# Second layer's attention by heads: order of ScalarE's copies and exponentials, and the product in four chunks from unit 4 on

### Which function is being tuned?

```python
b, s, _ = x.shape                                  # 4, 1024, 128
q = (x @ Wq).reshape(b, s, 16, 64)
k = (x @ Wk).reshape(b, s, 16, 64)
v = (x @ Wv).reshape(b, s, 16, 64)
scores = (1.0 / 8.0) * jnp.einsum('bqhd,bkhd->bhqk', q, k)
causal = jnp.triu(jnp.ones((s, s), dtype=x.dtype), k=1)
scores = scores - 50.0 * causal
attn = jax.nn.softmax(scores, axis=-1)
out = jnp.einsum('bhqk,bkhd->bqhd', attn, v).reshape(b, s, 16 * 64)
return out @ Wr
```

### What does the change do?

On TensorE the product of job J-1 runs in four chunks of four steps at units 4 to 7, where it ran in chunks of 3, 3, 3, 3 and 4 steps at units 3 to 7; its waits move with it. On ScalarE both halves of q are copied after the exponential of unit 1, where the second half came after that of unit 2; v is copied ahead of the exponential of unit 3, where it came after; the product is copied out ahead of the exponential of unit 7, where it came at the start of the next job.

```diff
-                        if w == 3 and job(J - 1):
+                        if w == 4 and job(J - 1):
                             if job(J + 1):
                                 pe.wait_ge(whole_done, 3 * (J + 1) + 3)
                                 pe.wait_ge(v_done, J + 2)
...
-                        if w >= 3 and job(J - 1):
-                            product(J - 1, range(3 * (w - 3), 3 * (w - 2) + w // 7))
+                        if w >= 4 and job(J - 1):
+                            product(J - 1, range(4 * (w - 4), 4 * (w - 3)))
...
-                        if w == 0 and job(J - 2):
-                            take_out(J - 2)
                         if w == 3 and job(J + 1):
                             split(J + 1, 2)
+                            values(J + 1)
+                        if w == 7 and job(J - 1):
+                            take_out(J - 1)
                         if job(J):
                             exps(J, w)
                         if w == 0 and job(J - 2):
                             take_output(J - 2)
-                        if w in (1, 2) and job(J + 1):
-                            split(J + 1, w - 1)
-                        if w == 3 and job(J + 1):
-                            values(J + 1)
+                        if w == 1 and job(J + 1):
+                            split(J + 1, 0)
+                            split(J + 1, 1)
```

### Where does the old version spend its time?

How to read it: one execution, slowest core, us unless ns; L and a number is a source line. 1 busy time by engine, 2 the same in 40 slices (tenths; PEclk the granted TensorE clock), 3 DMA queues, 4 the chain that set the end, 5 groups by cost and what they waited for, 6 DMA issues and landing times. The chain is left out here.

```text
span 4198.7 us, 91227 instructions
## 1 busy us (share of the span) xinstructions
PE 3466.3 (83%) x35156; PEld 2269.3 (54%) x35156; DVE 2847.5 (68%) x6676; ACT 2084.2 (50%) x4255; POOL 1290.6 (31%) x856
## 2 busy tenths in 40 slices
PE   6799999699958888888888888888668887588877
PEld 3455555378835555555555555555446663366652
DVE  4577777255557666766676667666668885588866
ACT  2255555333335555555555555555446663366643
POOL 0000000010012333233323332233268882388850
PEclk8699999689979999999999999999889998799988
DMA  3100000100011111111111111111100000000000
GB/s 128 54 21 22 24 24 9 37 1 0 0 42 42 37 44 44 42 38 42 44 43 39 40 44 44 39 40 44 28 18 1 1 0 5 23 1 1 0 6 20
DMA packets 314923, 118.81 MB, mean 28 GB/s; under 512 B 290499, under 2 KB 303947, under 8 KB 313868
## 3 DMA queue, kind: packets, MB, share of 16 engines
q1 hardware_dynamic: 314556, 113.84, 10.6%
HBM read 36.10 MB, written 10.53 MB: 11 GB/s over the span
## 5 line engine op out<-in xcount | busy, mean ns | idle before, releaser
L990 DVE CUSTOM_DVE_ANT_0 ps<-ps,a_later 128x1024 f32<-128x1024 f32 x512 | 630.5, 1232 | 572.9 <-PE ps L906 572.4
L1020 ACT ACTIVATE a_probs<-ps,a_row_min 128x1024 f32<-128x1024 f32 x512 | 571.2, 1116 | 803.5 <-DVE a_row_min L990 803.5
L942 PE MATMUL ps<-a_probs,a_v_all 32*64 32x256 f32 x16384 | 602.2, 426 | 206.9 <-issue 205.8
L996 DVE STREAM_TRANSPOSE a_probs<-a_probs 128x1024 f32<-128x1024 f32 x512 | 635.0, 1240 | 0.3 <-ACT a_probs L1020 0.2
L942 PEld LDWEIGHTS ps<-a_probs,a_v_all 32*64 32x64 f32 x16384 | 374.8, 146 | 396.4 <-issue 339.4
L871 POOL TENSOR_TENSOR a_q_part<-a_whole,a_q_part 128x512 fp32r<-128x512 f32 x128 | 162.7, 1271 | 1218.2 <-ACT a_whole L1029 1218.2
L906 PE MATMUL ps<-a_k_part,a_q_part 64*128 64x512 f32 x3072 | 523.1, 448 | 7.8 <-ACT a_probs L1020 7.3
L730 ACT ACTIVATE a_probs_T<-ps 128x512 f32<-128x512 f32 x576 | 312.5, 595 | 271.7 <-PE ps L584 228.2
L906 PEld LDWEIGHTS ps<-a_k_part,a_q_part 64*128 64x128 f32 x3072 | 266.0, 197 | 240.2 <-issue 190.4
L672 DVE TENSOR_REDUCE a_maxima<-ps 128x1 f32<-128x512 f32 (+3 forms) x512 | 246.4, 503 | 135.7 <-PE ps L556 135.2
L1648 ACT ACTIVATE t_probs<-ps,t_row_min 128x192 f32<-128x192 f32 x512 | 208.6, 420 | 73.6 <-DVE t_row_min L1739 69.5
(11 more groups left out here) (225 smaller groups left out, 6674.5 us busy)
## 6 DMA issues: line engine op xcount, KB each, us to landing
a_v_all<-a_v_own SPq DMA_DIRECT2D x1024, 64.0 KB, 2.1
qk_dram<-pj_part SPq DMA_DIRECT2D x16, 512.0 KB, 3.3
a_q_rows<-qk_dram SPq DMA_DIRECT2D x192, 32.0 KB
a_k_rows<-qk_dram SPq DMA_DIRECT2D x192, 32.0 KB
mirrored<-bias_dram SPq DMA_DIRECT2D x2, 2048.0 KB
a_w_raw<-in_w_out SPq DMA_DIRECT2D x128, 32.0 KB, 2.1
e_w<-in_w SPq DMA_DIRECT2D x3, 1024.0 KB
x<-in_x_in SPq DMA_DIRECT2D x4, 512.0 KB, 6.2
```

Of the source, the lines that this page charges most:

```text
L942: mm = pe.matmul(g.ps[cols, 4 + a, 0:8 * 32], v_all[J % 2][rows, b // 4, b % 4, :], probs[J % 2][rows, :, 32 * b:32 * b + 32], start=(s == ...
L990: dve.tensor_tensor_reduce(out=two, in0=two, in1=later[:, at:at + SEQ], scale=1.0, scalar=3e38, op0=ALU.add, op1=ALU.min, accum_out=row_mi ...
L996: dve.transpose(own, own).then_inc(turned, 1)
L1020: act.activation(probs[J % 2][:, w, :], two, ACT.Exp, bias=row_min[:, slot:slot + 1], scale=-1.0, accum_out=row_sum[:, J % 2, w:w + 1]).th ...
```

### What were the times without the change?

| | before |
|---|---|
| median of 3 runs | 4185.51 us |
| profiled execution, time | 4200.71 us |
| profiled execution, span | 4198.7 us |
| TensorE matmul busy, whole span | 3466.3 us (83%) |
| VectorE busy | 2847.5 us (68%) |
| ScalarE busy | 2084.2 us (50%) |
| the stage: first to last exponential starts | 1226.8 to 2992.7 us |
| matmul busy from 1232 to 2992 us | 1491.48 of 1760 us |

### What did the forecast say?

The prediction took TensorE to set the pace, about 27.5 us per head. Savings of 2.0 us idle, 1.4 clock and 0.7 projection wait sum to 4.1 us per head, 254 us over 62 heads: 3932 us, range 3895 to 4010.

### What happened to the run time?

Change in run time: -5.2%.

The changed kernel takes 3965.48 us (median, 3958.29 to 3982.91) against 4186.85 us before, a ratio of 0.9477 with a 95% interval of 0.9444 to 0.951: 221 us less, where 254 were forecast. It lies inside the predicted range.

The account below looks back on a forecast made before the run.

Parts of the forecast that it names:

- TensorE sets the pace of a head, and its gap ends with ScalarE's copy of v: TensorE takes about 27.5 us per head; its 3.3 us idle before the first product chunk ends with ScalarE's v copy.
- The gap falls from 3.3 to 1.3 us, 124 us in all: TensorE's idle ahead of the first product chunk: 1.3 us after unit 4's scores, not 3.3 after unit 3's; saves 2.0 per head.
- 11.12 us, the time of the queue: DMA queue time to spread v after the previous head's product ends, claimed as the next limit on v's copy.
- The first chunk runs at full clock and saves 1.4 us per head, 87 us: First product chunk on TensorE: if the shorter gap keeps the clock, it saves 1.4 us more per head.
- Copying the product out ahead of the last exponential saves 0.7 us per head, 43 us: Output projection on TensorE starts with almost no wait for the copied-out product, where it idled about 0.9 us; saves 0.7.
- All q copies ahead of the exponential of unit 2 make it 0.7 us later: On ScalarE, unit 2's exponential is expected about 0.7 us later because all q copies stand ahead of it.
- The strongest way to slower, half clock through units 4 to 7: Later exponentials and new waits keep TensorE at half clock; a head takes 30 us, total about 4340; slower has chance 0.03.

### Why was the prediction right, and which of its terms were off?

The main cause, shown: the copy of v ahead of the exponential of unit 3, together with the product one unit later, shortened TensorE's idle time ahead of the product from 206.9 to 124.7 us and kept TensorE's clock up. Before, the first chunk ran longer than at full clock in all of the first 62 heads, after in 11. With these two moves alone the kernel took 3947.3 us, no more than the 3965.48 us of the whole change; the product's move alone gave 4091.82 us, that of v alone 4055.34 us, and before it was about 4187.

- *TensorE sets the pace of a head, and its gap ends with ScalarE's copy of v.* Right for the kernel before: moving that copy alone gained 135 us though no engine had less to do. After the change the loop of product, spreading, copy of v and product sets the pace: 23.5 us in a head at full clock, where a head without the wait for the spreading took 22.06.
- *The gap falls from 3.3 to 1.3 us, 124 us in all.* The mechanism was named, that v's copy then waits for the spreading DMAs, but the term was mis-sized. The gap measured 2.01 us, a saving of 82 us. The copy of v waited 1.95 us per head for the DMAs. The forecast named 11.12 us, the time of the queue; in a head of the changed kernel where the queue took 10.63 us the copy started 12.25 us after the start of the spreading, so until the wait was over some 1.6 us more went by. Also, time taken out elsewhere in the head only brings the copy of v sooner to the same wait: with v and the product moved alone the gap was 1.42 us, near the forecast, and with the other two moves it was 2.01. The Trainium skill, in "DMA: Bandwidth & Descriptors", section "Anatomy of one DMA — SWDGE (gpsimd) path", has about 2.0 us of fixed time per DMA on GpSimd's path, most of it the receipt of the last write; an estimate for 64 KB by its fit is 2.15 us. The trace's median of 2.1 us from issue to landing, here for DMAs issued by SyncE, agrees.
- *The first chunk runs at full clock and saves 1.4 us per head, 87 us.* Right in direction, mis-sized in two ways. The first chunk itself gave less: before, it took 2.64 us on the mean of 62 heads, not the 2.87 us of the one head read, and after the change it was still slow in 11. Its time above full clock fell from 68 to 14 us, 54 us in all. But more than the first chunk had been slow, and product and scores together were busy 118.8 us less. The rest is about 38.6 us in the scores, 11 us in the second chunk, and 16 us because four chunks at full clock take 7.93 us per head and five took 8.18. Where the clock fell after the change, behind a gap of 2.59 us, the granted clock was 0.66 over 4.5 us and the chunk took 3.42 us; behind a gap of 1.78 us they were 1.00 and 1.99 us. The Trainium skill, in "TensorE: Matmul & The Clock Gate", section "What's actually happening", has two levels, 1.2 and 2.4 GHz, and activity that releases the lower one. The granted clock of 0.50 behind a gap before the change and of 1.00 behind the gap of 1.78 us agree with the two levels.
- *Copying the product out ahead of the last exponential saves 0.7 us per head, 43 us.* This step failed. The wait it aims at did fall, from 55.5 to 20.4 us, but it lies off the loop of product, spreading, copy of v and product. A head that starts earlier only reaches the wait for the spreading earlier. Without this move and that of the q copies, the projection's wait was 54.9 us again and the gap ahead of the product 89.4 us in place of 124.7: 34.5 us more at one place, 35.3 us less at the other. With its idle time split in this way the first chunk was slow in 2 heads in place of 11, and the kernel took 3947.3 us.
- *All q copies ahead of the exponential of unit 2 make it 0.7 us later.* It came 0.2 us later behind its scores (1.73 us against 1.52 on the mean).
- *The strongest way to slower, half clock through units 4 to 7,* did not occur: in the first 62 heads the last two chunks took 1.98 us each.

By these terms the traces show 82 + 119 + 35 = 236 us, beside 232 between the two profiled spans and 254 forecast. That the total came so near is in part luck: the gap gave 42 us less and the clock 32 us more than forecast, and the 35 us at the projection were paid back at the product. With the moves of v and the product alone the same terms are 117.5 + 132.7 + 0.6 = 250.8 us, beside 253.3 between the spans, so the forecast's total was reached without the term that it counted for the copy-out. That the spreading holds what is left of the gap in the changed kernel is shown by a second buffer for the copied-out v, which lifts the wait: 3842.05 us, 22.06 us per head, and 1.5 us of gap in the whole run.

Left open: the q copies and the copy of the product were undone together, never one by one. What they are worth once the spreading no longer limits was not tried. With both undone 0.83 us of gap were left even in heads where the copy of v did not wait, since ScalarE still copied the second half of q at that point; so the move of the q copies may count then.

### What carries over to other kernels?

When a change removes a wait, look for the loop that closes next, with its transfers counted to their landing and not to the end of their issue. Idle times on two places of one loop do not add up: shortening one lengthens the other until the loop itself is cut, here by a second buffer of 2 KB per partition. And a gap on TensorE costs more than its length when the matmuls behind it run at the lower clock, so price it with the busy time of those matmuls.

### What did the hardware show that was not expected?

The same 16 DMAs of 64 KB took their queue 10.46 us in some heads and up to 11.95 us in others of the same run, and the heads followed: 23.3 us at the shortest and mostly 23.3 to 24.8 us.

The clock did not follow the gap alone. With the product's move alone the gap was 2.62 us in all but one of 62 heads, yet the first chunk took 1.99 us in about a third of them and 2.5 to 3.7 us in the others. In the changed kernel a gap of 2.25 us was followed by a chunk of 3.43 us, and one of 2.79 us by a chunk of 1.99 us. Over the runs, a shorter gap went with fewer slow first chunks among the first 62 heads: all 62 at 3.3 us, 41 at 2.62 us with the product's move alone, 32 at a mean of 2.04 us with the copy of v alone, 11 at a mean of 2.01 us in the changed kernel, 2 at a mean of 1.42 us with both of these moves and no others, and none in the run with a second buffer, which had no gap. The third and fourth of these have nearly the same mean gap and differ all the same. What decides in a single head was not settled.
